# Moving a depthwise convolution to TensorE, and small steps between engines, in a state-space block with a ternary FFN

## What was changed

For tiles 6 to 15 the convolution is four matmuls with diagonal matrices of the taps: ScalarE copies the projection to SBUF, GpSimd makes the four diagonals of the tile (`diag_taps`), TensorE sums four shifted products in a PSUM bank (`convolve`), and ScalarE adds the bias on the way out (`conv_evac`). Tiles 0 to 5 stay on VectorE. h times g3 is written into up's buffer for the row tiles of the loop, after `times_up` alone and not after the squares. FFN row statistics of tiles whose number is not a multiple of 4 move from the second step to the first, and their normalisation from the third step to the second. In the loop ScalarE evacuates both halves of hT. Two small buffers are laid over others.

```diff
@@ -74,6 +74,8 @@
             if q == 1:
                 if k + 1 < KQ:
                     jobs.append(("dt", k + 1))
+                if k >= 1 and k + AHEAD < KQ:
+                    jobs.append(("conv", k + AHEAD))
                 if k >= 1:
                     jobs.append(("yzT", k - 1))
             if q == 2 and g >= 0:
...
@@ -302,7 +305,8 @@
                 return h_tail, 4 * (i - TAIL) + c + 1
             return {
                 "winT": (win_done, i + 1), "xprojT": (win_done, 3), "dtwT": (win_done, 4),
-                "ctxT": (ctxT_done, 2 * i + c + 1), "inproj": (conv_done, i + 1),
+                "ctxT": (ctxT_done, 2 * i + c + 1),
+                "inproj": (conv_done, i + 1) if i <= AHEAD else (tap_done, i + 1), "conv": (conv_done, i + 1),
                 "xproj": (xdbl_done, i + 1), "dt": (sp_log1p, i + 1), "yzT": (x1_done, i + 1),
                 "aT": (aT_done, i + 1), "gate": (silu_done, 4 * i + c + 1), "up": (up_done, 4 * i + c + 1),
                 "hT": (hT_act if c else hT_dve, i + 1), "down": (o_done, i + 1),
@@ -339,6 +343,10 @@
         def hidden(ft):
 
             return h[:, :] if ft < TAIL else hb[:, ft - TAIL, :, :].rearrange("p a l -> p (a l)")
+
+        def gained(ft):
+
+            return up_sb[:, :] if ft < TAIL else hidden(ft)
 
         def rows_of(ft):
 
...
@@ -563,8 +573,11 @@
             def h_gain(ft, i):
 
                 half = slice(H // 2 * i, H // 2 * (i + 1))
-                pool.wait_ge(hss_done, 2 * ft + i + 1)
-                g.tensor_tensor(hidden(ft)[:, half], hidden(ft)[:, half], g3b[:, half], ALU.mult).then_inc(h_mul, 1)
+                if ft < TAIL:
+                    pool.wait_ge(h_pool, 2 * ft + i + 1)
+                else:
+                    pool.wait_ge(hss_done, 2 * ft + i + 1)
+                g.tensor_tensor(gained(ft)[:, half], hidden(ft)[:, half], g3b[:, half], ALU.mult).then_inc(h_mul, 1)
 
             def times_up(ft, i):
 
@@ -588,6 +601,15 @@
                     pool.wait_ge(ld_c, 64 * (s // 16 + 1))
                 g.tensor_tensor(hb[:, s % 4, :, :], hb[:, s % 4, :, :], c_rep(s // 16), ALU.mult)\
                  .then_inc(hc_done, 1)
+
+            def diag_taps(m):
+
+                if m == AHEAD + 1:
+                    pool.wait_ge(ld_small, 64)
+                else:
+                    filled(pool, ("conv", m - 1))
+                g.tensor_tensor(diag_w[:, :, :], ident[:, :].unsqueeze(1).to_broadcast([P, DC, P]),
+                                conv_col[:, m % ET, :].unsqueeze(2).to_broadcast([P, DC, P]), ALU.mult).then_inc(tap_diag, 1)
 
             def first_half_c():
 
@@ -632,16 +654,21 @@
                     if q == 0 and gt >= 0:
                         times_up(gt, 0)
                         times_up(gt, 1)
+                        if f % ET:
+                            row_rstd(f)
                         h_gain(gt, 0)
                         h_gain(gt, 1)
+                    if q == 2 and k + 1 + AHEAD < KQ:
+                        diag_taps(k + 1 + AHEAD)
                     if q == 1:
                         if gt >= 0:
                             hidden_rstd(gt)
                         if k + 1 < KQ:
                             mul_du(k + 1)
                         z_rstd(k)
+                        if f >= 0 and f % ET == 0:
+                            row_rstd(f)
                         if f >= 0:
-                            row_rstd(f)
                             mul_gains(f)
             first_half_c()
             times_up(TAIL - 1, 0)
@@ -697,8 +724,16 @@
                 if m >= UB:
                     act.wait_ge(du_done, m - UB + 1)
                     act.wait_ge(skip_mm, m - UB + 1)
+                if m > AHEAD:
+                    a.activation(u[:, m % UB, :], bank(("inproj", m))[:, :], ACT.Copy).then_inc(tap_done, 1)
+                    return
                 a.activation(u[:, m % UB, :], bank(("inproj", m))[:, :], ACT.Identity, bias=convb_col[:, et:et + 1],
                              scale=conv_col[:, et, DC - 1:DC]).then_inc(tap_done, 1)
+
+            def conv_evac(m):
+                filled(act, ("conv", m))
+                a.activation(u[:, m % UB, :], bank(("conv", m))[:, :], ACT.Identity, bias=convb_col[:, m % ET:m % ET + 1])\
+                 .then_inc(conv_done, 1)
 
             def silu_u(m):
                 act.wait_ge(conv_done, m + 1)
@@ -818,7 +853,7 @@
 
                 act.wait_ge(h_scale, ft + 1)
                 for i in halves:
-                    half = hidden(ft)[:, H // 2 * i:H // 2 * (i + 1)]
+                    half = gained(ft)[:, H // 2 * i:H // 2 * (i + 1)]
                     a.activation(half, half, ACT.Copy, bias=QMAGIC, scale=h_sc[:, 4:5]).then_inc(h_quant, 1)
 
             def evac_aT(ft):
@@ -843,12 +878,13 @@
                 a.activation(squares, hidden(ft)[:, H // 2 * i:H // 2 * (i + 1)], ACT.Square,
                              accum_out=h_ss[:, i:i + 1]).then_inc(hss_done, 1)
 
-            def evac_hT(ft):
-
-                job = ("hT", ft, 1)
-                filled(act, job)
-                a.activation(hT[:, 8:16, :].rearrange("p a b -> p (a b)"), bank16(job), ACT.Copy, bias=-OFFSET16)\
-                 .then_inc(hT_act, 1)
+            def evac_hT(ft, halves):
+
+                for j in halves:
+                    job = ("hT", ft, j)
+                    filled(act, job)
+                    a.activation(hT[:, 8 * j:8 * j + 8, :].rearrange("p a b -> p (a b)"), bank16(job), ACT.Copy, bias=-OFFSET16)\
+                     .then_inc(hT_act if j else hT_dve, 1)
 
             for k in range(KQ):
                 b, et = divmod(k, ET)
@@ -856,10 +892,10 @@
                 for q in range(Q):
                     s = Q * k + q
                     if q == 2:
-                        if f >= 0:
+                        if f >= 0 and f % ET == 0:
                             normalise(f)
                         if g >= 0:
-                            evac_hT(g)
+                            evac_hT(g, (0, 1))
                     if q == 3 and f >= 0:
                         evac_aT(f)
                     if q == 0 and g >= 0:
@@ -880,6 +916,10 @@
                     if q == 1:
                         if k + 1 < KQ:
                             softplus(k + 1)
+                        if k >= 1 and k + AHEAD < KQ:
+                            conv_evac(k + AHEAD)
+                        if f >= 0 and f % ET:
+                            normalise(f)
                         if g >= 0:
                             quant_hidden(g)
                     if q == 2 and f >= 0:
@@ -925,7 +965,7 @@
                 gate_silu(ft, 1)
                 quant_hidden(ft - 1)
                 gate_silu(ft, 2)
-                evac_hT(ft - 1)
+                evac_hT(ft - 1, [1])
                 if ft + 1 < NT:
                     quant(ft + 1)
                 if ft == NT - 1:
@@ -937,7 +977,7 @@
                     evac_aT(ft + 1)
                 square_sum(ft, 1)
             quant_hidden(NT - 1, [0])
-            evac_hT(NT - 1)
+            evac_hT(NT - 1, [1])
 
         @block.vector
         def _(dve):
...
@@ -1163,7 +1203,7 @@
                     dve.wait_ge(h_gain_last, 1)
                 else:
                     dve.wait_ge(h_mul, 2 * ft + i + 1)
-                return mark(v.tensor_reduce(h_max[:, i:i + 1], hidden(ft)[:, H // 2 * i:H // 2 * (i + 1)], AX.X, ALU.max,
+                return mark(v.tensor_reduce(h_max[:, i:i + 1], gained(ft)[:, H // 2 * i:H // 2 * (i + 1)], AX.X, ALU.max,
                                             apply_absolute_value=True))
 
             def last_gain():
@@ -1216,25 +1256,27 @@
                     s = Q * k + q
                     add_input(s, 0)
                     if q == 1:
-                        if k < EARLY:
-                            convolve(k + AHEAD)
+                        if k == 0:
+                            convolve(AHEAD)
                     if q == 2:
-                        if f >= 0:
+                        if f >= 0 and f % ET == 0:
                             row_bias(f)
-                        if g >= 0:
-                            evac_hT(g)
                     scan(s, 0)
                     add_input(s, 1)
                     if q == 3 and g >= 0:
                         output(g)
-                    if q == 1 and EARLY <= k < KQ - AHEAD:
-                        convolve(k + AHEAD)
                     if q == 1 and g >= 0:
                         ss = square_total(g)
                         hidden_max(g, 0)
                         after(ss)
                         mean_square(g)
                         top = hidden_max(g, 1)
+                    if q == 0 and f >= 0 and f % ET:
+                        link(row_stats(f))
+                        link(row_aggr(f))
+                        row_var(f)
+                    if q == 1 and f >= 0 and f % ET:
+                        row_bias(f)
```

(25 more changed lines are left out.)

## The computation

```python
x_in = einsum('ed,bld->bel', in_proj_w, ctx)                 # DI = 512 channels, L = 512
xc = depthwise_conv(x_in, conv_w, taps=4, causal)            # u[l] = sum_j w[3-j] * x_in[l-j]
u  = silu(xc + conv_b)
x_dbl = x_proj_w @ u;  dt_lo, Bm, Cm = split(x_dbl)
delta = softplus(dt_proj_w @ dt_lo + dt_proj_b)
state = state * exp(delta * A) + (delta * u) * Bm            # 16 states a channel
y = (sum(state * Cm) + D * u) * silu(layernorm(x))
x = x + tanh(g_xattn) * y
# FFN: rows of layernorm(x), RMS norm, times a gain, quantised to 8 bits, ternary weights
h = silu(bit_linear(xn, w1, g1)) * bit_linear(xn, w2, g2)    # 2048 wide
x = x + tanh(g_ffn) * bit_linear(h, w3, g3)                  # h times g3, row maximum, quantised
```

## The kernel as it stood

| what | value |
| --- | --- |
| time, median of 3 (lowest to highest) | 814.97 us (814.53 to 815.8) |
| the profiled execution: its own time, its span | 812.6 us, 810.8 us |
| mean granted TensorE clock | 0.781 of full |
| busy: TensorE, VectorE, ScalarE, GpSimd | 620.2, 673.3, 550.5, 548.2 us |

### Profiler output for the unedited kernel

The page is one execution under the profiler, slowest core; times in us unless marked ns, Lnnn a source line. Parts: engine busy times, 40 slices in busy tenths (PEclk is TensorE's granted clock), DMA queues, the critical chain, the costliest instruction groups (busy, mean ns, idle before and its releaser), DMA issues.

```text
span 810.8 us, 7802 instructions
## 1 busy us (share of the span) xinstructions
PE 620.2 (76%) x2260; PEld 239.7 (30%) x2260; DVE 673.3 (83%) x808; ACT 550.5 (68%) x797; POOL 548.2 (68%) x288
## 2 busy tenths in 40 slices
PE   6555557786679696979787878987887969686985
PEld 3211112434252232323232222232322323233442
DVE  3489887787787989899989999898989898957663
ACT  4587954744969586776767685959595867556671
POOL 2027376948487878778777797787878687865631
PEclk9766677796869596877778685959595959697997
DMA  4488852627931111143111111134111020000000
GB/s 99 98 279 270 322 149 65 205 67 187 285 89 31 50 39 46 46 95 87 50 49 37 45 46 26 57 91 104 39 50 42 27 52 27 13 14 0 27 14 26
DMA packets 38457, 67.80 MB, mean 84 GB/s; under 512 B 10848, under 2 KB 13408, under 8 KB 36240
## 3 DMA queue, kind: packets, MB, share of 16 engines
q1 hardware_dynamic: 38416, 67.31, 29.1%
HBM read 46.32 MB, written 4.46 MB: 63 GB/s over the span
## 4 chain that ended last, share of the span: by engine, by line
PE 38%; DVE 28%; ACT 11%; issue 10%; POOL 10%; DMA 2%; SPq 1%; DVEq 0%; ACTq 0%; POOLq 0%
PE ring L1432 11%; DVE hb L1019 11%; PE y_ps L1410 7%; PE ring L1497 7%; PE du_ps L1397 5%; DVE dbu_ps L1010 5%; POOL hb L589 3%; POOL h L567 3%; ACT dA L765 3%; PE ring L1345 2%; DVE u L965 2%; ACT L907 2%; POOL hb L567 2%; DVE h_max L1166 2%; PE ring L1369 1%
## 5 line engine op out<-in xcount | busy, mean ns | idle before, releaser
L589 POOL TENSOR_TENSOR hb<-hb,bc_rep 128x2048 f32<-128x2048 f32 x63 | 284.9, 4522 | 101.9 <-DVE hb L1019 91.5
L1019 DVE TENSOR_TENSOR_SCAN hb<-dA,dbu_ps 128x1024 f32<-128x1024 f32 x128 | 292.2, 2283 | 16.7 <-ACT dA L765 9.5
L1010 DVE TENSOR_TENSOR dbu_ps<-du_ps,bc_rep 128x1024 f32<-128x1024 f32 x128 | 157.7, 1232 | 31.8 <-PE du_ps L1397 26.7
L765 ACT ACTIVATE dA<-dl_rep,a_neg 128x511 f32<-128x511 f32 x252 | 160.7, 710 | 14.8 <-DMA dl_rep<-delta 9.7
L1397 PE MATMUL du_ps<-du,sel_q 32*128 32x512 f32 x128 | 100.3, 874 | 54.1 <-DVE dbu_ps L1010 54.1
L1410 PE MATMUL y_ps<-hb,sel_s 128*32 128x512 f32 x512 | 124.2, 630 | 1.5 <-POOL hb L589 1.5
L1497 PE MATMUL ring<-w3T,hT 128*128 128x512 fp8e4 x256 | 92.3, 530 | 20.0 <-issue 20.0
L574 POOL TENSOR_TENSOR h<-h,up_sb 128x1024 f32<-128x1024 f32 x24 | 56.5, 2355 | 19.0 <-ACT up_sb L783 18.8
L567 POOL TENSOR_TENSOR h<-h,g3b 128x1024 f32<-128x1024 f32 x24 | 56.1, 2358 | 14.3 <-ACT work L843 13.9
L1345 PE MATMUL ring<-ident,yz 128*128 128x128 f32 x64 | 15.5, 387 | 54.0 <-DVE yz L1137 54.0
L544 POOL TENSOR_TENSOR delta<-delta,relu 128x512 f32<-128x512 f32 x15 | 19.0, 1267 | 54.9 <-DVE delta L989 54.9
(11 more groups left out here) (167 smaller groups left out, 998.8 us busy)
## 6 DMA issues: line engine op xcount, KB each, us to landing
dl_rep<-delta SPq DMA_DIRECT2D x252, 64.0 KB, 2.0
bc_rep<-bc_scratch SPq DMA_DIRECT2D x32, 256.0 KB, 5.0
h<-in_L_ffn_w_dram SPq DMA_DIRECT2D x8, 1024.0 KB, 7.5
x<-in_L_ffn_w_dram SPq DMA_DIRECT2D x8, 1024.0 KB, 6.4
up_sb<-in_L_ffn_w_dram SPq DMA_DIRECT2D x8, 1024.0 KB, 6.3
xt<-in_x_dram SPq DMA_DIRECT2D x16, 256.0 KB, 3.4
out_dram<-x SPq DMA_DIRECT2D x16, 256.0 KB, 2.0
ctx_nat<-in_ctx_dram SPq DMA_DIRECT2D x4, 512.0 KB, 5.3
```

The source lines that it names most:

```text
L589: g.tensor_tensor(hb[:, s % 4, :, :], hb[:, s % 4, :, :], c_rep(s // 16), ALU.mult)\
L765: ins = a.activation(dA[:, s % 2, i, 1:L], dl[:, 1:L], ACT.Exp, scale=a_neg[:, s % 16, i:i + 1])
L1010: v.tensor_tensor(dbu_ps[:, :, :], du_ps[:, :].unsqueeze(1).to_broadcast([P, 2, L]), b_rep(b)[:, 2 * half:2 * half + 2, :], ALU.mult).then ...
L1019: v.tensor_tensor_scan(hb[:, s % 4, 2 * half:2 * half + 2, :].rearrange("p a l -> p (a l)"), dA[:, s % 2, 2 * half:2 * half + 2, :].rearra ...
```

## On the chip

| what | before | after |
| --- | --- | --- |
| time, median of 4 runs (lowest to highest) | 814.75 us (814.21 to 815.8) | 793.68 us (792.03 to 794.68) |
| span of the profiled execution | 810.8 us | 792.9 us |
| mean granted TensorE clock | 0.781 | 0.823 |
| VectorE busy | 673.3 us | 647.5 us |

A forecast was written before the change was run, and what follows sets the result against it. The prediction took the steady loop, about 42 us a block, as bounded mostly by VectorE. Its terms, 19 + 6 = 25 us less, minus 2 for the later start of down, gave 23 us less: 792 us, range 781 to 806.

The forecast's parts named there:

- VectorE's work at its busy share: Blocks 5 to 10: 17.5 us of taps and hT evacuations leave VectorE; at a busy share of 93% the time falls 19 us.
- The 6 us for h times g3 in blocks 11 to 15: GpSimd's h times g3, ahead of the maxima, no longer waits 1.27 us for ScalarE's squares: 1.2 us a block, 6 in all.
- The 2 us for a later start of down: ScalarE evacuates the other half of hT in series ahead of down, which starts later: 2 us taken off the gain.
- TensorE's side: Four fp32 products a tile take 4.0 us on TensorE, where it idled 4.69 us for yz.
- The other side: Products at skip_term's rate, 8.3 us a tile, delay du's broadcast by 3.6 us in ten blocks: 828 us; slower, chance 0.07.
- The clock, counted as nothing: Products in TensorE's idle gap for yz may also hold up its clock; nothing counted for it.
- Blocks before 5: In blocks 1 to 4 VectorE is less loaded and TensorE shares the time with weight transposes: 0 counted.

## Afterwards

### Why the prediction was right, and where its sum was not

**The time and the direction were right.** 792 us was forecast, with a range of 781 to 806; measured were 793.68 us against 814.75 us. That the total came within 2 us is in part luck: one term was too large, and another, that was missing, made up for it.

**What brought it.** The main cause is that the three multiply-adds of the convolution (the taps) left VectorE's part of a chain that goes round once a block: down, gate/up on TensorE, h times up and h times g3 on GpSimd, the row maxima, yz and a scan on VectorE, quantisation and transposition of h, and down again. With the taps put back alone the kernel took 806.2 us, 12.5 us more; with four products that nobody reads left in their place on TensorE, which hold its clock up, it took 802.9 us, so 9.1 of the 12.5 us are the taps on VectorE itself (in the profiled runs 4.2 of 8.4 us; of the 7.4 us that fell in blocks 5 to 11, 5.0). The second cause is the earlier row statistics: put back alone they cost 8.3 us (802.0 us). h times g3 in up's buffer is worth 2.5 us and hT on ScalarE 2.9 us. These add up to 26.2 us against the 21.1 us measured: a part is worth more where the others are in place, as the convolution was, with 12.5 us against 7.4 us alone.

**The step that was mis-sized: VectorE's work at its busy share.** The prediction took 17.5 us of work off VectorE in blocks 5 to 10, divided by the busy share of 0.93 and got 19 us, with hT's 7.5 us counted like the taps. The profile after shows those blocks 12.1 us shorter (260.0 to 247.9 us). VectorE is the busiest engine, but in block 10 of the kernel after TensorE holds the chain for 21 of 41 us, from down to the last gate/up product, and there VectorE has slack: its waits for du rose from 26.7 to 34.4 us over the kernel. Only work that stood in the chain counted, and only until another engine's path became the longer one. hT stood in it before (0.68 us of block 10, between two products with B), but once the row statistics and the taps were gone the way over ScalarE decided: with hT back on VectorE blocks 5 to 11 took 0.8 us less, and in the profiled run 2.9 us were lost from block 15 on, of which twelve products of down at the lower clock are 1.2. The convolution moved alone, with the rest as before, brought 7.4 us, and not 24: up to the maxima the chain then waited for ScalarE's squares and GpSimd.

**The step that was missed: the row statistics.** The prediction gave their move no term. It adds nothing to any engine and takes nothing away, but in the second step they stood in VectorE's chain and made ScalarE's normalisation late, and that stood in its list ahead of hT. With them there in the otherwise changed kernel, down started 5.88 us after the quantisation of h began, against 4.44 us. These 8.3 us made up for the term above.

**The 6 us for h times g3 in blocks 11 to 15**, 1.2 us each, did not come by this step. The four turns from block 11 to 15 got 3.5 us shorter by all parts together (167.5 to 164.0 us) and the rest of the kernel 2.1 us (117.4 to 115.3 us), and with h times g3 alone put back the four turns did not get longer (164.1 us). The wait of 1.27 us was read rightly from the trace; that the chain would gain all of it was not.

**The 2 us for a later start of down** were wrong in sign. It started sooner, 4.44 us after the quantisation against 4.97 us before, as the normalisation no longer stood between. ScalarE evacuates the first half while the second is transposed, which leaves 0.26 us of the series in block 9 and nothing in most others.

**TensorE's side held.** Four fp32 products were priced at 4.0 us and took 3.69 us, in a gap of 4.69 us that yz had left. The other side, in which they run at half rate and delay du, did not come. Groups of four products with as many columns, bf16 against fp8, follow each other every 0.87 us in gate/up (457.50 to 458.37 us of the profile after); the fp32 four take 3.69 us to the end of the last. The Trainium skill, FP8 and Floating Point Precision, TensorE Precision Notes, has true FP32 go through the array in four passes; the trace agrees, 3.69 us against four times 0.87.

**The clock, counted as nothing, brought some.** The granted clock rose from 0.77 to 0.87 of 2.4 GHz over 262 to 472 us. With the taps on VectorE and four products without use in the gap, it stood at 0.86 and the kernel took 802.9 us, 3.4 us less than without the products. In block 10 TensorE came out of a wait of 4.89 us at 1.2 GHz (du in 2.07 us), and with the products at 2.4 GHz (1.12 us). The Trainium skill, TensorE: Matmul & The Clock Gate, What's actually happening, says that the throttled state is the default and activity lifts it; the runs agree. Most of what ran faster stood outside the chain: in block 10 nothing waited for the du that got quicker, while the start of down and the du in it still ran at half the clock, in 1.87 and 2.00 us. In block 7 the clock reached the chain, and that turn alone got 2.1 us shorter.

**Blocks before 5** were counted as 0, and the stretch up to yz of block 5 changed by 0.2 us, with the taps of five of the ten tiles gone from it.

### What to carry to other kernels

The busy share of the busiest engine doesn't price work that leaves it: follow the chain of waits once round a block, and count only what stands between its links. Look for items whose move costs no engine anything but that stand ahead of the chain's next link in an in-order list; moving a row's statistics and its normalisation one step earlier was worth 8.3 us here, while hT, 7.5 us of work taken off the busiest engine, was worth 2.9 us. Gains of such moves don't add: the convolution on TensorE brought 7.4 us alone and 12.5 us with the others.

### What was not expected of the hardware

Four fp32 matmuls whose result nobody reads, put into a wait of TensorE, made the kernel 3.4 us faster (medians of 806.2 and 802.9 us), with a mean granted clock of 0.87 instead of 0.78 over 266 to 437 us. And the phase of the clock moves with small shifts: in block 15 the same twelve products of down took 4.02 us in the kernel after, and 5.23 us with half of hT back on VectorE, where they began 0.6 us earlier, which undid that lead.
